# Cross attention stage: x transposed for the queries and the linears by VectorE and DMA, in place of TensorE

### What does this kernel compute?

```python
# x: [4, 1024, 512], ctx: [4, 64, 512], 16 heads of 32
def xattn(q, k, v, mask, Wq, bq, Wk, bk, Wv, bv, Wo, bo):
    qh = (q @ Wq.T + bq) ...;  kh = (k @ Wk.T + bk) ...;  vh = (v @ Wv.T + bv) ...
    scores = einsum('bhqd,bhkd->bhqk', qh, kh) / sqrt(32)
    scores = where(mask, scores, -1e9)
    out = einsum('bhqk,bhkd->bhqd', softmax(scores), vh)
    return out @ Wo.T + bo

def ffn(x, weight, aux_weight1, aux_weight2, bias):   # "the linears"
    return tanh(x @ weight @ aux_weight1 @ aux_weight2 + bias)

x = layernorm(x + xattn(x, ctx, ctx, mask, ...))
x = layernorm(x + ffn(x, ...))
```

### What does the change do?

- x tiles 8 to 31, for the queries: VectorE turns 32 by 32 blocks in place (x_turned), and the SP queue moves the blocks to their places in XT with 16 transfers a tile (x_moved). Tiles 0 to 7 stay with TensorE.
- x2 tiles 0 to 24, for the linears: VectorE turns the blocks (x2_turned), four transfers on the SP queue store them to DRAM (x2_stored), and one transfer issued by ScalarE loads them into XL, whose chunks are now interleaved. The last seven tiles stay with TensorE.
- linear(n) runs in slot n + 4 instead of n + 3, behind the queries; what follows it on the other engines is one slot later; project takes the other PSUM bank.
- VectorE's order in a slot starts with total, added, biased instead of biased, total, added.

The diff (blank lines and some context are left out):

```diff
@@ -77,6 +77,7 @@
         self.GTd, self.AOd = self.dram("unit_gT", (B * C, P, T)), self.dram("attended", (P, B * C, T))
+        self.X2d = self.dram("x2_turned", (2, P, D))
         self.X1d = self.dram("x_turned", (2, P, D))
@@ -872,6 +873,9 @@
+        XB = [sb(f"XB{n}", [P, D]) for n in range(2)]
+        s_xt, d_xt = sem("x_turned"), [sem(f"xT_moved{n}") for n in range(2)]
         RS = 3
@@ -883,12 +887,25 @@
+        BY_PE = 2 * B
         x_bank = lambda n: n if n < B else XTB
+        later = lambda n: BY_PE <= n < NT
         x_tile = lambda n: k.x_tile(n % B, n // B)
         there = lambda n: 0 <= n < NT
-        SLOTS = range(-2 * B, NT + 5)
+        SLOTS = range(-2 * B, NT + 6)
+        LAST = NT - 7
+        by_blocks = lambda n: 0 <= n < LAST
+        XB2 = [sb(f"XB2{n}", [P, D]) for n in range(2)]
+        XLT = XL[:, :, :].rearrange("p c t -> p (c t)")
+        in_chunks = lambda x: x.rearrange("p (t c) -> p c t", c=C)
+        s_tu, d_tu, d_xl = sem("x2_turned"), [sem(f"x2_stored{n}") for n in range(2)], sem("x2T_load")
@@ -898,12 +915,35 @@
                     e.dma_start(t[:, :], rows_of(a[n])).then_inc(s_lb.sem, 16)
+                def x_moved(n):
+                    g, at = n // B, n % B * P
+                    e.wait_ge(s_xt.sem, s_xt.at(n - BY_PE + 1))
+                    e.wait_ge(s_q.sem, s_q.at(C * (g - 1)))
+                    for i in range(4):
+                        for j in range(4):
+                            e.dma_start(XT[g % 2][32 * j:32 * j + 32, :, at + 32 * i:at + 32 * i + 32],
+                                        XB[n % 2][32 * i:32 * i + 32, :].rearrange("p (c j t) -> p j c t", c=C, j=4)[:, j]
+                                        ).then_inc(d_xt[n % 2].sem, 16)
+                def x2_stored(n):
+                    e.wait_ge(s_tu.sem, s_tu.at(n + 1))
+                    e.wait_ge(d_xl.sem, d_xl.at(16 * (n - 1)))
+                    for i in range(4):
+                        e.dma_start(k.X2d[n % 2].rearrange("(j p) w -> p j w", j=4)[:, :, P * i:P * i + P],
+                                    XB2[n % 2][32 * i:32 * i + 32, :].rearrange("p (j w) -> p j w", j=4)).then_inc(d_tu[n % 2].sem, 16)
...
                 e.dma_start(bg[:, :], rows_of(a["L1_attn_bg"])).then_inc(s_next.sem, 16)
+                for s in SLOTS:
+                    if by_blocks(s - 3):
+                        x2_stored(s - 3)
+                    if later(s + 2 * B + 1):
+                        x_moved(s + 2 * B + 1)
                 e.wait_ge(s_next.sem, s_next.at(48))
@@ -929,14 +969,15 @@
                 def add_bias(n):
...
                         e.wait_ge(s_lb.sem, s_lb.at(32))
-                    e.wait_ge(s_t.sem, s_t.at(n + 1))
+                    e.wait_ge(s_t.sem, s_t.at(min(n + 1, BY_PE)))
+                    e.wait_ge(s_xt.sem, s_xt.at(n - BY_PE + 1))
                     e.tensor_tensor(x_tile(n), x_tile(n), bo[:, :], ALU.add).then_inc(s_xb.sem, 1)
...
                         weights(s - 1)
-                    if there(s - 4):
-                        e.wait_ge(s_v3.sem, s_v3.at(s - 3))
+                    if there(s - 5):
+                        e.wait_ge(s_v3.sem, s_v3.at(s - 4))
                         e.tensor_tensor(rs3[:, :], ve3[:, :], k.mhalf[:, 0:1], ALU.pow).then_inc(s_r3.sem, 1)
@@ -956,24 +997,26 @@
                 def transpose_x(n):
-                    e.wait_ge(s_xe.sem, s_xe.at(n - 11))
                     if n > B:
...
                 def transpose_x2(n):
                     e.wait_ge(s_x2.sem, s_x2.at(n + 1))
-                    e.wait_ge(s_tc.sem, s_tc.at(min(n + 12, NT)))
-                    e.wait_ge(s_xe.sem, s_xe.at(n))
+                    e.wait_ge(s_tc.sem, s_tc.at(BY_PE))
+                    e.wait_ge(s_xe.sem, s_xe.at(n - LAST))
                     transposed(XTB, x_tile(n), s_xl)
                 def query(i):
                     g, m = i // C, i % C
-                    e.wait_ge(s_tc.sem, s_tc.at(B * g + B))
+                    e.wait_ge(s_tc.sem, s_tc.at(min(B * g + B, BY_PE)))
+                    for d in d_xt:
+                        e.wait_ge(d.sem, d.at(256 * (B // 2) * (g - 1)))
                     s = i - B
                     e.wait_ge(s_qe.sem, s_qe.at(i - 1))
-                    e.wait_ge(s_a2.sem, s_a2.at(s - 2))
+                    e.wait_ge(s_lbd.sem, s_lbd.at(s - 4))
                     for c in range(C):
@@ -1008,58 +1051,57 @@
+                    e.wait_ge(s_qe.sem, s_qe.at(min(s + B + 1, NT)))
+                    e.wait_ge(s_lbd.sem, s_lbd.at(n - 2))
+                    for c in range(C):
+                        mm = e.matmul(bank[turn(s, 2)][:, :], AT[:, c, :], WoT[:, c, :], start=(c == 0), stop=(c == C - 1))
+                    mm.then_inc(s_o.sem, 1)
+                def linear(n):
+                    s = n + 4
+                    if by_blocks(n):
+                        e.wait_ge(d_xl.sem, d_xl.at(16 * (n + 1)))
+                    else:
+                        e.wait_ge(s_xe.sem, s_xe.at(n - LAST + 1))
+                    e.wait_ge(s_a2.sem, s_a2.at(min(s - 2, NT)))
                     e.wait_ge(s_lbd.sem, s_lbd.at(n - 1))
                     for c in range(C):
-                        mm = e.matmul(bank[turn(s, 1)][:, :], AT[:, c, :], WoT[:, c, :], start=(c == 0), stop=(c == C - 1))
-                    mm.then_inc(s_o.sem, 1)
-                def linear(n):
-                    s = n + 3
-                    e.wait_ge(s_xe.sem, s_xe.at(n + 1))
-                    e.wait_ge(s_qe.sem, s_qe.at(min(s + B + 1, NT)))
-                    e.wait_ge(s_a2.sem, s_a2.at(min(n, NT)))
-                    for c in range(C):
-                        mm = e.matmul(bank[turn(s, 2)][:, :], XL[:, c, :], WF[:, c, :], start=(c == 0), stop=(c == C - 1))
+                        mm = e.matmul(bank[turn(s, 1)][:, :], in_chunks(XLT)[:, c, :], WF[:, c, :], start=(c == 0), stop=(c == C - 1))
                     mm.then_inc(s_l.sem, 1)
                 for s in SLOTS:
-                    if there(s + 2 * B):
+                    if 0 <= s + 2 * B < BY_PE:
                         transpose_x(s + 2 * B)
...
                         query(s + B)
+                    if there(s - 4):
+                        linear(s - 4)
                     if there(s - 2):
                         weigh(s - 2)
-                    if there(s - 3):
+                    if there(s - 3) and not by_blocks(s - 3):
                         transpose_x2(s - 3)
...
                         project(s - 2)
-                    if there(s - 3):
-                        linear(s - 3)
...
             def _(e):
...
                 for s in SLOTS:
-                    if there(s + 2 * B):
+                    if 0 <= s + 2 * B < BY_PE:
                         n = s + 2 * B
                         e.wait_ge(s_t.sem, s_t.at(n + 1))
-                        e.wait_ge(s_q.sem, s_q.at(C * (n // B - 1)))
-                        e.activation(XT[(n // B) % 2][:, :, (n % B) * P:(n % B + 1) * P], four(bank[x_bank(n)][:, :]), ACT.Copy).then_inc(s_tc.sem, 1)
+                        e.activation(XT[n // B][:, :, (n % B) * P:(n % B + 1) * P], four(bank[x_bank(n)][:, :]), ACT.Copy).then_inc(s_tc.sem, 1)
                     if there(s - 2):
...
                         e.activation(PT[:, :, :], PTB.rearrange("p (n t) -> p n t", n=H // 2), ACT.Copy).then_inc(s_pe.sem, 1)
-                    if there(s - 4):
-                        n = s - 4
-                        e.wait_ge(s_lbd.sem, s_lbd.at(n + 1))
-                        e.activation(TH[:, :], TH[:, :], ACT.Tanh).then_inc(s_th.sem, 1)
                     if there(s + B):
@@ -1073,11 +1115,20 @@
                         e.activation(AT[:, :, :], four(bank[AB][:, :]), ACT.Copy).then_inc(s_ae.sem, 1)
-                    if there(s - 3):
+                    if by_blocks(s - 3):
                         n = s - 3
-                        e.wait_ge(s_xl.sem, s_xl.at(n + 1))
+                        e.wait_ge(d_tu[n % 2].sem, d_tu[n % 2].at(64 * (n // 2 + 1)))
                         e.wait_ge(s_l.sem, s_l.at(n))
-                        e.activation(XL[:, :, :], four(bank[XTB][:, :]), ACT.Copy).then_inc(s_xe.sem, 1)
+                        e.dma_start(XLT, k.X2d[n % 2]).then_inc(d_xl.sem, 16)
+                    elif there(s - 3):
+                        n = s - 3
+                        e.wait_ge(s_xl.sem, s_xl.at(n - LAST + 1))
+                        e.wait_ge(s_l.sem, s_l.at(n))
+                        e.activation(in_chunks(XLT), four(bank[XTB][:, :]), ACT.Copy).then_inc(s_xe.sem, 1)
+                    if there(s - 4):
+                        n = s - 4
+                        e.wait_ge(s_lbd.sem, s_lbd.at(n + 1))
+                        e.activation(TH[:, :], TH[:, :], ACT.Tanh).then_inc(s_th.sem, 1)
                     if there(s):
@@ -1123,13 +1174,13 @@
                     e.wait_ge(s_xb.sem, s_xb.at(n + 1))
```

(27 more changed lines are left out.)

### What did one profiled run look like?

The page is one execution under the profiler, slowest core; times in us unless marked ns, Lnnn a source line. Parts: engine busy times, 40 slices in busy tenths (PEclk is TensorE's granted clock), DMA queues, the critical chain, the costliest instruction groups (busy, mean ns, idle before and its releaser), DMA issues. The chain is left out here.

```text
span 2661.0 us, 37030 instructions
## 1 busy us (share of the span) xinstructions
PE 2529.5 (95%) x12813; PEld 1610.8 (61%) x12813; DVE 1961.4 (74%) x3322; ACT 716.3 (27%) x1043; POOL 866.2 (33%) x900
## 2 busy tenths in 40 slices
PE   8999998999999898999998879999999999999998
PEld 3444544555555465555554447777777777777775
DVE  4788403666667556777778858888888888888886
ACT  1111222333332225656568711000000000000000
POOL 2222203455545346767677721111111111111000
PEclk9999999999999999999999979999999999999999
DMA  5444121000000175454544431222222222222111
GB/s 177 142 149 176 56 89 44 1 0 1 1 1 1 36 175 132 126 130 125 132 116 129 136 119 43 53 53 52 53 53 54 54 54 54 54 54 54 46 38 38
DMA packets 360326, 199.58 MB, mean 75 GB/s; under 512 B 176431, under 2 KB 322223, under 8 KB 359118
## 3 DMA queue, kind: packets, MB, share of 16 engines
q1 hardware_dynamic: 329462, 172.23, 24.1%
q10 hardware_dynamic: 30680, 24.98, 3.3%
HBM read 98.38 MB, written 60.29 MB: 60 GB/s over the span
## 5 line engine op out<-in xcount | busy, mean ns | idle before, releaser
L2143 PE MATMUL bank<-tiles,tl_XQT 128*128 128x512 f32 (+1 forms) x768 | 323.5, 565 | 1.2 <-issue 1.2
L2148 PE MATMUL bank<-tiles,tl_XQT 128*128 128x512 f32 (+1 forms) x768 | 318.0, 557 | 0.0
L2160 PE MATMUL bank<-tiles,tl_HT 128*128 128x512 f32 x682 | 302.1, 599 | 5.3 <-DMA tl_HT<-tl_tmp 5.3
L2143 PEld LDWEIGHTS bank<-tiles,tl_XQT 128*128 128x128 f32 x768 | 235.8, 309 | 79.2 <-issue 15.4
L2148 PEld LDWEIGHTS bank<-tiles,tl_XQT 128*128 128x128 f32 x768 | 237.0, 309 | 65.3
L2222 ACT ACTIVATE tl_HQ<-bank 128x512 f32<-128x512 f32 (+1 forms) x96 | 53.9, 562 | 802.3 <-PE bank L2143 756.5
L2160 PEld LDWEIGHTS bank<-tiles,tl_HT 128*128 128x128 f32 x682 | 219.5, 325 | 73.8 <-issue 9.0
L1425 POOL TENSOR_SCALAR_AFFINE_SELECT tiles<-tiles 128x512 f32<-128x512 f32 x256 | 180.4, 707 | 173.1 <-ACT tiles L1654 156.4
L2090 POOL TENSOR_TENSOR tl_rs<-tl_ve,mhalf 128x1 f32<-128x1 f32 x29 | 15.9, 549 | 525.3 <-DVE tl_ve L2301 525.3
L1753 DVE SCALAR_TENSOR_TENSOR tiles<-tiles,bank 128x1024 f32<-128x1024 f32 (+1 forms) x128 | 141.7, 1149 | 20.9 <-PE bank L1529 20.8
L1430 POOL TENSOR_SCALAR_AFFINE_SELECT tiles<-tiles 128x512 f32<-128x512 f32 x224 | 154.3, 689 | 0.0
(11 more groups left out here) (303 smaller groups left out, 4715.9 us busy)
## 6 DMA issues: line engine op xcount, KB each, us to landing
tl_HT<-tl_tmp SPq DMA_DIRECT2D x248, 44.0 KB, 1.9
tl_HT<-tl_tmp ACTq DMA_DIRECT2D x248, 44.0 KB, 2.0
fp_weights<-space_quant ACTq DMA_DIRECT2D x33, 256.0 KB, 2.1
X<-in_x SPq DMA_DIRECT2D x8, 1024.0 KB, 10.6
v<-tiles SPq DMA_DIRECT2D x32, 256.0 KB, 2.6
unit_g<-tiles SPq DMA_DIRECT2D x32, 256.0 KB, 2.8
unit_gT<-tiles SPq DMA_DIRECT2D x128, 64.0 KB, 2.3
la_GN<-unit_g SPq DMA_DIRECT2D x128, 64.0 KB, 2.1
```

The costliest lines, as they stand in the source:

```text
L2143: mm = e.matmul(bank[(2 * q) % 3][:, 0:w], chunk(XQT[n % 2], c), WgT[q][:, :, c, :], start=(c == 0), stop=(c == C - 1))
L2148: mm = e.matmul(bank[(2 * q + 1) % 3][:, 0:w], chunk(XQT[n % 2], c), WuT[q][:, :, c, :], start=(c == 0), stop=(c == C - 1))
L2160: mm = e.matmul(bank[DOWN][:, :], chunk(HT, q), WdT[:, q, :], start=(q == 0), stop=(q == IC - 1))
```

### How long did it take before?

| quantity | before |
|---|---|
| median of 3 runs (lowest to highest) | 2661.01 us (2658.53 to 2662.42) |
| profiled execution, its time and its span | 2662.73 us, 2661.0 us |
| this stage | about 420 to 906 us of the span |
| 460 to 820 us, busy: TensorE, VectorE, GpSimd, ScalarE | 100%, 66%, 51%, 34% |
| granted TensorE clock there | 1.00 |
| DMA moved there | 0 to 1 GB/s |
| the same turning in the next stage: store to DRAM of 64 KB, load of 256 KB, issue to landing | 1.8 us, 3.2 us |
| block moves of 16 KB in the last stage (tl_XT<-tl_X4B), issue to landing | 1.8 us |
| TensorE weight load from chunks side by side (L1023) and from interleaved chunks (L1579) | 190 ns, 311 ns |

### Faster or slower?

The kernel needs nearly the same time, 0.36% less.

The changed kernel takes 2652.22 us (median of 9 runs, 2648.38 to 2656.76); the kernel before, in the same comparison, 2662.23 us. The ratio is 0.9964, with a 95% interval of 0.9955 to 0.9973: about 10 us less. The forecast was 2642.5 us, 18.5 us under the 2661.01 us measured before it. The profiled execution of the changed kernel has a span of 2646.6 us.

What follows compares the result with a forecast made beforehand. VectorE was taken to bound the steady slot at about 14.15 us. Savings of 16.8 us (slots 3 to 23), 1.3 (0 to 2) and 1.4 (24 to 27) made 19.5, one kept back for jitter: 2642.5 us, within 2636 to 2653.

Steps and rivals of the forecast that it cites:

- filling and draining stay alike: First and last slots of the stage: no change beyond the transposes lost in slots 0 to 2 (1.3 us) and 24 to 27 (1.4 us).
- a loop of about 14.17 us: VectorE in a steady slot: 13.04 us without its wait for the scores, lengthened by the x2 transpose, at most about 1.13 us.
- TensorE's own account: TensorE in a steady slot: 14.96 us less 0.49 us of x2 and 0.44 us of x transposes, so 14.03 us needed.
- the transpose of x hides: VectorE in a steady slot: this transpose, at most about 1.13 us, fits where VectorE idles 2.23 us for GpSimd.
- no new wait beyond tenths: DMA work and interleaved weight loads: x2's store and load, about 5 us together, fit before the linear; added waits stay within tenths.
- the moves have a queue to themselves: DMA work runs on its own queue, and x for the queries has more than a slot to arrive.

### Why was the prediction wrong?

The kernel was forecast to fall by 18.5 us, to 2642.5 us, in a range of 2636 to 2653. It fell from 2662.23 to 2652.22 us: faster, as forecast, and just within the range, but the gain was 10 us, little more than half of the forecast.

**The main cause: the drain lost 9.2 us.** The step that failed was "filling and draining stay alike". Between slot 27 and the end of the stage the profiled executions took 92.18 us before and 101.39 us after. The prediction put the reordering (linear a slot later, ahead of the scores, project in the other bank) at nothing in those slots. Linear now writes the bank that project of the slot before has filled, so it waits for VectorE's attended pass, the one that reads project's result out of that bank. While queries run, TensorE has a query of 3.44 us to do first, and no wait shows. From slot 28 on it stood idle 2.83 us a slot, with the scores behind it. VectorE, which had not waited for the scores there before, now waited 1.22 us for them, and the slot grew by as much, from 13.06 to 14.27 us. It is a closed loop: the attended pass follows the masking pass on VectorE, the linear waits for the attended pass, the scores for the linear, and the next masking pass for the scores.

With only the banks and their guards exchanged in those slots, in the same order, the kernel took 2641.08 us, 0.9927 of the kernel before against 0.9964 of the changed one, and the drain 89.47 us. With the order of the change alone, and all transposes left on TensorE, the same wait of 2.83 us was there, the drain took 98.22 us, and the kernel 2666.14 us, 1.0023 of the one before. So the loss belongs to the order and its banks. What the interleaved operand adds is small: behind the wait the linear took 3.79 us instead of the 3.67 of that second run, and the slot 14.27 instead of 14.15.

The semaphore was in the diff. Before, the query of slot s waited for s_a2 at s - 2, and the linear for s_a2 at min(n, NT) with n = s - 3; now the query has no wait on s_a2, and the linear waits for it at min(s - 2, NT). In words: the wait for the attended pass of the slot just before has moved from the query, which the drain does not have, to the linear, which it has.

The Trainium skill (PSUM — Partial Sum Buffer, PSUM bank collisions raise a hardware error) gives the rule to guard PSUM with semaphores by bank and quadrant, and not by address. By that rule, which bank a result goes to is a dependency even where the data have nothing to do with each other. The run with exchanged banks shows what such a dependency costs: it differs in bank and guard, and the wait of 2.83 us is gone. What happens without a guard no run here shows.

**The clock took a part of that.** Behind such idle stretches two linears of the drain took 1.7 us more each (5.49 us instead of 3.79 in the first), and the granted clock of 820 to 900 us was 0.96 and 0.90 where it had been 1.00 and 0.96. That is a fall to the lower of the two levels, 1.2 GHz, for part of a stretch, since single matmuls of the line reached 1057 ns against a median of 592. The kernel before had one such place too, 1.7 us in three groups. With the banks exchanged the clock was 1.00 from slot 27 to slot 31. The Trainium skill (TensorE: Matmul & The Clock Gate, What's actually happening) says that the gate follows how busy the array has been; the trace agrees in direction, though only two of the five waits of 2.8 us were followed by a slow group.

**The steady slots: the number held, the bound did not.** The forecast was 14.15 us a slot and 0.8 us saved; the slot lasts 14.12 us and saves 0.83, 15.63 us over 19 slots. The forecast had VectorE bound the slot, with a loop of about 14.17 us, and TensorE behind it with 14.03. It is the other way round. Where VectorE was once 0.13 us late, TensorE's scores kept their pace and VectorE caught up with a round of 14.00 us, so its loop was put too high by at least 0.17. In the run with the later block moves it went round in 14.00 and 14.02 us after a delay, with both transposes in its loop. TensorE's own account was 0.09 short: 0.93 us of transposes went, and 0.10 came back where groups follow others than before (from the start of the scores to that of project, 1.83 us instead of 1.73). One term was too high and the other too low, so the closeness of 14.15 is partly luck. That the transpose of x hides held: VectorE spends 0.70 us on it in a wait for GpSimd of which 1.63 us are left. That of x2 takes 1.10 us in the loop.

**The filling: near by cancelling.** Slots 0 to 3 were forecast to save 2.1 us and saved 1.66. Inside there are two effects of about 3.5 us each that the prediction did not have.

- The order alone shortens the filling from 51.93 to 48.45 us. Before, a query waited 2.27 us for the attended pass and then took 5.37 us; with the new order it does not wait and takes 3.60. It is the same moved wait as in the drain: the first slots have queries and no linear yet.
- Against it, the 64 block moves of the first four tiles filled 42 us of the SP queue, while slots of 9 to 12 us went by. The query that needs them waited 1.90 us and then ran at the lower clock, 1.8 us longer, and the first store of x2, and with it the load that the linear needs, stood behind the same moves. That slot took 17.86 us. With the moves begun four slots later it took 14.12 us. Here the step "no new wait beyond tenths" failed: that the moves have a queue to themselves was true, but the queue's own time was not counted.

### What carries over to other kernels?

When an instruction is moved within a software pipeline, its waits must be gone through once for each phase: filling, steady, draining. A wait that another piece of work covers in the steady phase appears where that work has run out, and what hid the wait here was the query, which the last slots do not have. The same exchange of banks gained 3.5 us in the filling and lost 6 in the drain. A rotation of PSUM banks made for the full slot may deserve another one for the drain. And a queue that only issues transfers has a length of its own: compare the number of issues times their duration with the shortest slot, not with the usual one.

### What did the runs show that was not expected?

- A move of 16 KB in blocks holds the SP queue about 0.66 to 0.69 us (64 in 42.00 us, 16 in 11.03 us in another slot), a store of 64 KB about 0.5 us (4 in 1.98). A steady slot's 20 issues take 13.0 us of 14.12. The Trainium skill (VectorE: DVE Perf Modes, The three transpose paths) says that VectorE transposes blocks of 32 by 32 only. The trace agrees in that 16 moves a tile follow, which put those blocks in place.
- VectorE's transpose of 128 by 512 float32 takes 0.70 us into adjacent elements and 1.10 us where the result is interleaved by four.
- A weight load from interleaved chunks took 308 ns against 190 ns. In a steady slot it stayed hidden: linear's group takes 3.60 us before and after. Behind an idle stretch of the drain it did not quite: 3.79 us against 3.67 with chunks side by side, a difference of 0.12 us, as much as one weight load is longer.
